# A table of expert visits made ahead of the third block's keys by values, and a ring of twelve places for first-layer weights

## The chip, the core and the metric

The kernel runs on one core of a Trainium2 chip. The metric is the device time of one execution in microseconds (us); lower is better. TensorE does the matrix products (PE in the rows, PEld for its weight loads), VectorE (DVE) and ScalarE (ACT) the elementwise work, GpSimd (POOL) elementwise work and the transfers that scatter by index, and SyncE (SP) issues the plain transfers.

## The reference

A block of a transformer on 2048 tokens (8 batches of 256) with 128 channels, all in float32: a layer norm, then the sum of the input, a linear attention and a mixture of eight experts of which each token uses two.

```python
xn = layernorm(x)
# attention: 16 heads of 8 channels, phi(z) = elu(z) + 1
Q, K, V = xn @ Wq, xn @ Wk, xn @ Wv
Kv = sum over l of phi(K)[l, m] * V[l, n]        # per batch and head
K1 = sum over l of phi(K)[l, m]
att = (phi(Q) @ Kv) / (phi(Q) @ K1 + 1e-6) @ Wo
# experts
probs = softmax(xn @ gate_w.T + gate_b)
vals, idx = top_k(probs, 2)
h = relu(xn @ w1[e] + b1[e]);  y = h @ w2[e] + b2[e]
ffn = sum over the two chosen e of vals * y[e]
out = x + att + ffn
```

## The kernel before

The 2048 tokens are 16 tiles of 128, and four tiles are a block of the attention stage. All engines run programs written out by hand; each engine takes its instructions in that order, and semaphores tie them together. Nothing is scheduled by a planner, so the order of the calls in each engine's block is the order on the chip.

**The first stage** (to about 46.5 us) has the layer norm, the projections, the attention and the routing. Every token has an unordered pair of experts. A matrix product with ones (`rank_rows`) ranks the tokens by pair; `pair_starts` and `places` on VectorE turn that into each token's slot in the sorted order, `slot`. GpSimd then scatters the normalised rows, tile by tile, into a buffer in DRAM (`dispatch`, line 455, 16 scatters), and afterwards SyncE loads the sorted rows back as five groups `xs` (`load_rows`, line 373). `load_rows` waits until all 16 scatters have landed (`dispatched`).

**The table of visits.** A sorted tile meets only some experts. The second stage makes NI = 59 visits, each a pair of a sorted tile and an expert, with places to spare. Which tile and which expert each visit has is worked out on the chip: four small instructions on VectorE (`visits`, lines 698 to 707) find the pairs that meet, a product on TensorE (`order_visits`, line 964) numbers them, two instructions on VectorE (`order_visits`, lines 711 and 713) make a one-hot matrix, a product on TensorE (`make_table`, line 968) picks the offsets, and VectorE writes `table` (`keep_table`, line 718). SP, PE and DVE read offsets from the table into registers (`offsets_of`, the TENSOR_LOADs of line 343).

**The second stage** runs over the visits. For visit i, `first_product` (line 1062) multiplies the first weights of the visit's expert by the transposed rows, ScalarE adds the bias and takes the relu into `h` (line 556), `second_product` (line 1075) multiplies by the second weights, all of which stand in SBUF, and VectorE adds the gated result to `acc` (line 803). TensorE transposes the sorted rows ahead of that (`transpose_rows`, line 1045). When a tile's last visit is done, GpSimd adds the tile to the output by index (`give_back`, line 471). A first weight is 129 KB, and `load_w1` (line 380) brings it into place i % NW of the ring `w1_now`; load i waits until the relu of visit i - NW has read its place. SP issues the first NW loads once `table` is there, then the five loads of `xs`, then the other weight loads, with the four stores of the base result (`store_base`, line 368) between them.

The attention stage's names, for the steps below: `finish_k`, `mask_kv`, `divide`, `finish_q` (VectorE: phi of K, the per-head mask on keys by values, the division, phi of Q), `late_gates` (gate values of tiles 8 to 15), `keys_values` (line 980), `numerator` (1001), `project_q` (958), `transpose_att` (1012), `project_out` (1026 and 1031). The number in brackets is the block, 0 to 3.

Of the kernel before, what the change touches and what calls it, by code (L numbers as in the profile page):

```python
# [15 lines left out]
P = 128  # L16
# [61 lines left out]
def linear_attention_with_pair_sorted_experts(nc, x, ident_in_dram, wkvg, wq, wo, gate_b, w1b, w2, b2_blocks, consts,  # L78
# [5 lines left out]
    NBLK = T // 4  # L84
# [9 lines left out]
    LOADS, AHEAD = 8, 3  # L94
    BOUND = visits_bound(T)
    NI = BOUND[-1]
    NH, NHP, NYP, NW = 4, 3, 3, 6
    assert D == P and R == 2 and NBLK == 4 and E == 8 and NP == E * (E - 1) // 2
    assert sorted_dram.shape == (T * P, ROW)

# [14 lines left out]
    with ExitStack() as ctx:  # L115
# [92 lines left out]
        vg_four = [banks[:, i:i + 2, 0:R * (D + E)].rearrange("p b (r n) -> p b r n", r=R) for i in (2, 6, 2, 6)]  # L208
        k_ps = [banks[:, i, :].rearrange("p (t d) -> p t d", t=4) for i in (4, 1, 0, 5)]
        rank_ps = banks[:, 5, 0:(T + 1) * NP].rearrange("p (t c) -> p t c", c=NP)  # L210
        order_ps = banks[:, 6, 0:1]
        table_ps = banks[0:3, 6, P:P + NI]
        kv_ps = [banks[:, i, :] for i in (6, 7, 6, 6)]
        num_ps = [banks[:, 2:4, :] if k % 2 == 0 else banks[:, 0:2, :] for k in range(NBLK)]
        gatesT_ps = banks[0:4 * E, 5, :]
# [100 lines left out]
        def blk_cols(k):  # L316
            return slice(k * BW, (k + 1) * BW)
# [23 lines left out]
        def offsets_of(engine, row, i, top):  # L341

            return nc.values_load_multi_w_load_instructions(
                table[row:row + 1, i:min(i + LOADS, NI)], engines=[engine], min_val=0, max_val=top,
                skip_runtime_bounds_check_because="sums of one-hot picks from a table of offsets")[1]
# [3 lines left out]
        @block.sync  # L349
        def _(sp):  # L350
            def load_x(i):
                a, b = PARTS[i]
                sp.dma_start(x_tok[:, a:b, :].rearrange("p (b r) d -> p b r d", r=R),
                             x_view[:, a // R:b // R]).then_inc(x_in[i], 16)

            for i in range(len(PARTS)):
                load_x(i)
            sp.dma_start(cst[:], consts).then_inc(consts_in, 16)
            sp.dma_start(gate_bias[:], gate_b.partition_broadcast(P)).then_inc(gate_b_in, 16)
            sp.dma_start(wq_f[:], wq).then_inc(wq_in, 16)  # L360
            sp.dma_start(wo_f[:], wo).then_inc(wo_in, 16)
            sp.dma_start(b2_f[:], b2_blocks).then_inc(b2_in, 16)
            sp.dma_start(w2_all[:], w2).then_inc(w2_in, 16)

            def store_base(k):

                sp.wait_ge(res_done, k + 1)
                sp.dma_start(out_view[:, 2 * k:2 * k + 2],
                             res[:, blk_tiles(k), :].rearrange("p (b r) d -> p b r d", r=R)).then_inc(base_out, 16)

            def load_rows(n):
                a, b = XGROUPS[n]
                sp.dma_start(xs[:, a * ROW:b * ROW].rearrange("p (s c) -> p s c", c=ROW), sorted_view[:, a:b, :]
                             ).then_inc(xs_in[n], 16)

            def load_w1(i, woff):

                if i >= NW:
                    sp.wait_ge(h_done, KC * (i - NW + 1))
                sp.dma_start(w1_now[:, i % NW, :], w1b[:, bass.ds(woff, WROW)]).then_inc(w1_in[i % NW], 16)  # L380

            sp.wait_ge(table_done, 1)
            woffs = offsets_of(mybir.EngineType.SP, 0, 0, W_TOP)
            for i in range(NW):
                load_w1(i, woffs[i])
            sp.wait_ge(dispatched, 16 * T)
            for n in range(len(XGROUPS)):
                load_rows(n)
            for i in range(NW, NI):
                if i % LOADS == 0:  # L390
                    woffs = offsets_of(mybir.EngineType.SP, 0, i, W_TOP)
                load_w1(i, woffs[i % LOADS])
                if NW < i <= NW + NBLK:
                    store_base(i - NW - 1)
            sp.wait_ge(out_written, 16 * T)
# [207 lines left out]
        def _(dve):  # L603
# [61 lines left out]
            def choose(half):  # L665

                ts = LATE if half else EARLY
                dve.wait_ge(idxk_done, pairs_known(ts.stop - 1))
                nc.vector.tensor_tensor(chosen[:, ts], expert_keys.unsqueeze(1).unsqueeze(1).to_broadcast([P, 8, TOP, E]),
                                        idxk[:, ts, :].unsqueeze(3).to_broadcast([P, 8, TOP, E]), ALU.is_equal  # L670
                                        ).then_inc(chosen_done, 1)
# [59 lines left out]
            def late_gates():  # L731
                dve.wait_ge(exp_dve_done, 1)
                nc.vector.reduce_sum(expsum[:, LATE], expd[:, LATE, :], AX_X).then_inc(gate_step, 1)
                dve.wait_ge(gate_step, 1)
                nc.vector.reciprocal(rexpsum[:, LATE], expsum[:, LATE]).then_inc(gate_step, 1)
                dve.wait_ge(gate_step, 2)
                nc.vector.tensor_tensor(gate2[:, LATE, :], expd[:, LATE, 0:TOP],
                                        rexpsum[:, LATE].unsqueeze(2).to_broadcast([P, 8, TOP]), ALU.mult
                                        ).then_inc(gate_step, 1)
                dve.wait_ge(gate_step, 3)  # L740
                dve.wait_ge(chosen_done, 2)
                nc.vector.tensor_tensor(gated[:, LATE], chosen[:, LATE],
                                        gate2[:, LATE, :].unsqueeze(3).to_broadcast([P, 8, TOP, E]), ALU.mult
                                        ).then_inc(gate_step, 1)
                dve.wait_ge(gate_step, 4)
                nc.vector.tensor_tensor(xrow[:, LATE, D + 1:D + 1 + E], gated[:, LATE, 0, :], gated[:, LATE, 1, :], ALU.add
                                        ).then_inc(row_dve_done, 1)
                dve.wait_ge(gated_done, 1)
                nc.vector.tensor_tensor(gates[:], gated[:, :, 0, :], gated[:, :, 1, :], ALU.add).then_inc(gates_done, 1)
# [8 lines left out]
            def finish_q(k):  # L758

                dve.wait_ge(qexp_done, 2 * k + 2)  # L760
                nc.vector.scalar_tensor_tensor(out=qf[:, blk_cols(k)], in0=qf[:, blk_cols(k)], scalar=1.0,
                                               in1=q_relu[:, blk_cols(k)], op0=ALU.min, op1=ALU.add).then_inc(qf_done, 1)
# [82 lines left out]
            finish_k(2)  # L845
            divide(0)
            finish_q(1)
            choose(1)
            late_gates()
            mask_kv(2)  # L850
            finish_k(3)
            divide(1)
            finish_q(2)
            mask_kv(3)
            finish_q(3)
            visits()
            divide(2)
            order_visits()
            divide(3)
            keep_table()  # L860
            residual(0)
            residual(1)
            residual(2)
# [17 lines left out]
        def _(pe):  # L881
# [65 lines left out]
            def project_q(k):  # L947

                if k == 0:
                    pe.wait_ge(wq_in, 16)  # L950
                    pe.wait_ge(v_done, 6)
                elif k == 1:
                    pe.wait_ge(kexp_done, 2)
                elif k == 2:
                    pe.wait_ge(att_done, 2)
                else:
                    pe.wait_ge(kvmask_done, 2)
                nc.tensor.matmul(q_ps[k], wq_f[:], xT[:, blk_cols(k)], start=True, stop=True).then_inc(q_done, 1)  # L958

            def order_visits():  # L960

                pe.wait_ge(table_step, 4)
                pe.wait_ge(kvmask_done, NBLK)
                nc.tensor.matmul(order_ps, before, visited[:], start=True, stop=True).then_inc(order_done, 1)

            def make_table():
# [98 lines left out]

            def second_product(i, woff):
                pe.wait_ge(h_done, KC * (i + 1))
                if i == 0:
                    pe.wait_ge(table_done, 1)
                elif i < NYP:  # L1070
                    pe.wait_ge(res_done, NBLK - NYP + 1 + i)
                else:
                    pe.wait_ge(acc_done, i - NYP + 1)
                for c in range(KC):
                    last = nc.tensor.matmul(y_ps[i % NYP], h[:, i % NH, c, :],  # L1075
                                            w2_all[:, bass.ds(woff + c * D, D)],
                                            start=(c == 0), stop=(c == KC - 1))
                last.then_inc(l2_done, 1)
# [26 lines left out]
            keys_values(2)  # L1105
            project_k(3)
            numerator(1)
            transpose_att(0)
            project_q(2)
            keys_values(3)  # L1110
            project_q(3)
            transpose_gates()
            numerator(2)
            numerator(3)
            transpose_att(1)
            order_visits()
            project_out(0)
            make_table()
            transpose_att(2)
            project_out(1)  # L1120
            transpose_att(3)
            project_out(2)
            pe.wait_ge(table_done, 1)
            toffs = offsets_of(mybir.EngineType.PE, 1, 0, T_TOP)
            woffs = offsets_of(mybir.EngineType.PE, 0, 0, W_TOP)
            project_out(3)
# [62 lines left out]
```

## Time and profile before

| | us |
|---|---|
| median of 3 runs (lowest to highest) | 113.93 (113.03 to 114.43) |
| span of the profiled execution, the time that the profile gives for it | 113.1 |
| TensorE busy in the span | 98.2 (87%) |
| ScalarE, VectorE, GpSimd busy | 61.7, 55.8, 50.5 |

The rows come from one profiled execution. Its span runs from the first to the last instruction; a row's time stands from the span's start. A line such as "[1.11 <-DMA w_now<-in_w1b]" says that the engine stood idle for 1.11 us before the row's instructions and what ended that.

### The profile page before, as it was taken

Reading aid. Unit: us, or ns where it says so; the run is one execution under the profiler, and the core shown is the slowest. Engines: PE = TensorE matmul, PEld = TensorE weight load, DVE = VectorE, ACT = ScalarE, POOL = GpSimd, SP = SyncE. Lnnn points to the kernel's source line nnn. Section 1 sums busy time; section 2 is a strip of 40 time slices with the busy share of each in tenths; the row PEclk is TensorE's granted clock in tenths of the full one; section 3 lists DMA queues with packets and bytes.
Section 4 is the critical chain, followed back from the end, with each engine's and each line's share of the span. In section 5 each row is a group of like instructions: output and inputs, shape, how many; then the busy total and the mean of one; then the engine's idle time right before and its main releaser. Section 6 shows DMA issues by size and latency. Waiting matters only on the chain.

```text
span 113.1 us, 2881 instructions
## 1 busy us (share of the span) xinstructions
PE 98.2 (87%) x770; PEld 89.8 (79%) x770; DVE 55.8 (49%) x222; ACT 61.7 (55%) x175; POOL 50.5 (45%) x61
## 2 busy tenths in 40 slices
PE   6948796999998999789969999999799999999600
PEld 6937675697777889579958999999799999999500
DVE  0898589799979932303423333334333333433400
ACT  4369796733662121156735676776467767666200
POOL 5026402577777684110005005051423558787870
PEclk9999999999999999999999999999999999999996
DMA  3996000012111147888873646658747787994522
GB/s 95 298 319 245 9 6 0 0 66 62 50 53 50 54 123 231 214 231 269 261 217 103 127 136 163 169 148 172 148 121 163 159 174 165 198 168 66 46 23 23
DMA packets 16704, 15.06 MB, mean 133 GB/s; under 512 B 1937, under 2 KB 16273, under 8 KB 16561
## 3 DMA queue, kind: packets, MB, share of 16 engines
q1 hardware_dynamic: 13584, 12.50, 37.9%
q0 software_dynamic: 2816, 2.18, 13.7%
q10 hardware_dynamic: 288, 0.20, 0.6%
q8 instruction: 7, 0.11, 0.4%
q14 instruction: 9, 0.07, 0.2%
HBM read 11.64 MB, written 3.23 MB: 131 GB/s over the span
## 4 chain that ended last, share of the span: by engine, by line
PE 61%; DMA 11%; DVE 8%; ACT 6%; issue 4%; SPq 3%; POOLq 2%; POOL 1%; DVEq 0%
PE banks L1062 19%; PE banks L1075 18%; DMA w_now<-in_w1b 9%; PE banks L980 4%; PE banks L1031 4%; PE banks L1026 4%; PE banks L1001 3%; ACT xrow L508 2%; DMA x_tok<-in_x 2%; PE banks L913 2%; PE banks L1012 2%; POOLq L115 2%; PE banks L925 2%; PE banks L958 2%; POOL out L471 1%
## 5 line engine op out<-in xcount | busy, mean ns | idle before, releaser
L556 ACT ACTIVATE h<-banks,w_now 128x128 f32<-128x128 f32 x118 | 36.8, 364 | 20.4 <-PE banks L1062 20.1
L471 POOL DMA_INDIRECT out<-acc,token x16 | 25.0, 1562 | 33.5 <-DVE acc L803 32.3
L803 DVE SCALAR_TENSOR_TENSOR acc<-banks,xs,acc 128x128 f32 x59 | 20.7, 351 | 37.9 <-PE banks L1075 37.4
L1062 PE MATMUL banks<-xsT,w_now 128*128 x236 | 36.5, 278 | 1.9 <-DMA w_now<-in_w1b 1.7
L1075 PE MATMUL banks<-w_all,h 128*128 x236 | 36.0, 277 | 0.2 <-DVE acc L803 0.2
L1062 PEld LDWEIGHTS banks<-xsT,w_now 128*128 128x128 f32 x236 | 31.0, 192 | 2.8 <-issue 2.7
L1075 PEld LDWEIGHTS banks<-w_all,h 128*128 128x128 f32 x236 | 30.9, 192 | 0.6 <-issue 0.5
L455 POOL DMA_INDIRECT sorted_dram<-xrow,slot x16 | 16.2, 1011 | 5.4 <-issue 4.3
L540 ACT COPY attT<-banks 128x512 f32<-128x512 f32 x4 | 2.3, 585 | 7.2 <-PE banks L1012 7.2
L913 PE MATMUL banks<-wkvg_f,xT 128*128 128x136 f32 x32 | 4.8, 289 | 1.6 <-ACT xT L514 1.5
L980 PEld LDWEIGHTS banks<-vext,kf 128*128 128x128 f32 x32 | 4.1, 190 | 2.7 <-DVE kf L755 2.7
L913 PEld LDWEIGHTS banks<-wkvg_f,xT 128*128 128x128 f32 x32 | 4.0, 190 | 2.2 <-issue 1.5
L885 PE MATMUL banks<-ones 128*128 128x128 f32 x22 | 4.7, 405 | 1.0 <-POOL ones L400 1.0
L790 DVE TENSOR_TENSOR res<-banks,x_tok 128x512 f32<-128x512 f32 x4 | 2.7, 686 | 5.3 <-PE banks L1031 5.3
L885 PEld LDWEIGHTS banks<-ones 128*128 128x128 f32 x22 | 4.5, 315 | 1.0 <-POOL ones L400 1.0
L610 DVE BATCH_NORM_STATS2 stats<-x_tok 128x6 f32<-128x128 f32 x16 | 3.7, 278 | 3.2 <-DMA x_tok<-in_x 3.2
L1001 PE MATMUL banks<-kv,qf 128*128 128x144 f32 x32 | 4.7, 291 | 0.5 <-issue 0.5
L980 PE MATMUL banks<-vext,kf 128*128 128x144 f32 x32 | 4.7, 296 | 0.2
L1001 PEld LDWEIGHTS banks<-kv,qf 128*128 128x128 f32 x32 | 4.1, 190 | 0.9 <-issue 0.9
L530 ACT ACTIVATE kf<-banks 128x512 f32<-128x512 f32 x4 | 2.4, 592 | 4.4 <-PE banks L925 4.4
L1031 PE MATMUL banks<-wo_f,attT 128*128 128x128 f32 x32 | 4.6, 288 | 0.0
L1026 PE MATMUL banks<-b_f,gatesT 32*128 32x128 f32 x32 | 4.6, 283 | 0.0
(99 smaller groups left out, 107.8 us busy)
## 6 DMA issues: line engine op xcount, KB each, us to landing
w_now<-in_w1b SPq DMA_DIRECT2D x59, 129.0 KB, 2.8
w_all<-in_w SPq DMA_DIRECT2D x1, 1032.0 KB, 7.0
out<-res SPq DMA_DIRECT2D x4, 256.0 KB, 3.3
xs<-sorted_dram SPq DMA_DIRECT2D x3, 276.0 KB, 4.5
x_tok<-in_x SPq DMA_DIRECT2D x3, 256.0 KB, 4.4
xs<-sorted_dram SPq DMA_DIRECT2D x2, 138.0 KB, 2.4
x_tok<-in_x SPq DMA_DIRECT2D x2, 128.0 KB, 2.4
sorted_dram<-xrow,slot POOLq DMA_INDIRECT x16, 2.4
```

The source lines that it names most:

```text
L455: nc.gpsimd.indirect_dma_start(out=sorted_dram, out_offset=bass.IndirectOffsetOnAxis(ap=slot[:, t:t + 1], axis=0), in_=xrow[:, t, :], in_o ...
L471: nc.gpsimd.indirect_dma_start(out=out_rows, out_offset=bass.IndirectOffsetOnAxis(ap=token[:, s:s + 1], axis=0), in_=acc[:, s * D:(s + 1) ...
L556: nc.scalar.activation(h[:, i % NH, c, :], h_ps[i % NHP][:, c * P:(c + 1) * P], ACT.Relu, bias=w1_now[:, i % NW, H + c:H + c + 1]).then_in ...
L803: nc.vector.scalar_tensor_tensor(out=mine, in0=y_ps[i % NYP], scalar=xs[:, bass.ds(goff, 1)], in1=mine, op0=ALU.mult, op1=ALU.add).then_in ...
L885: last = nc.tensor.matmul(where, ones[:], ones[:], start=True, stop=True)
L913: last = nc.tensor.matmul(vg_four[b // 2][:, b % 2, r, :], xT[:, (R * b + r) * P:(R * b + r + 1) * P], wkvg_f[:, D:KVG], start=True, stop= ...
L980: last = nc.tensor.matmul(kv_ps[k][:, 256 * b:256 * b + NV], kf[:, t, :], vext[:, t, :], start=(r == 0), stop=(r == 1))
L1001: last = nc.tensor.matmul(num_ps[k][:, j // 2, (j % 2) * NV:(j % 2 + 1) * NV], qf[:, t * P:(t + 1) * P], kv[:, t // 2, :], start=True, sto ...
L1026: nc.tensor.matmul(wo_ps[k][:, j * P:(j + 1) * P], gatesT[:, k * P:(k + 1) * P], b2_f[:, j * P:(j + 1) * P], start=(j == 0), stop=False)
L1031: last = nc.tensor.matmul(wo_ps[k][:, j * P:(j + 1) * P], attT[:, t * P:(t + 1) * P], wo_f[:], start=False, stop=(j == 3))
L1062: last = nc.tensor.matmul(h_ps[i % NHP][:, c * P:(c + 1) * P], w1_now[:, i % NW, c * P:(c + 1) * P], xsT[:, bass.ds(toff, P)], start=True, ...
L1075: last = nc.tensor.matmul(y_ps[i % NYP], h[:, i % NH, c, :], w2_all[:, bass.ds(woff + c * D, D)], start=(c == 0), stop=(c == KC - 1))
```

## The change

Three things. First, the table of visits is made earlier: VectorE's `visits` moves from behind `finish_q(3)` to ahead of `choose(1)`, its `order_visits` and `keep_table` to both sides of `mask_kv(2)`; TensorE's `order_visits` moves to behind `numerator(1)` and `make_table` to behind `project_q(2)`, ahead of `keys_values(3)`. Second, the two small products write to free columns of PSUM bank 7 and not to bank 6, so that `order_visits` loses its wait for all four masks, and `project_q(3)`, which overwrites bank 7, now waits for `table`. Third, the ring `w1_now` has twelve places and not six; SP issues twelve loads, with a second read of the table after the eighth, once `table` is there.

```diff
-    NH, NHP, NYP, NW = 4, 3, 3, 6
+    NH, NHP, NYP, NW = 4, 3, 3, 12
...
-        order_ps = banks[:, 6, 0:1]
-        table_ps = banks[0:3, 6, P:P + NI]
+        order_ps = banks[:, 7, NV:NV + 1]
+        table_ps = banks[0:3, 7, 256 + NV:256 + NV + NI]
...
             sp.wait_ge(table_done, 1)
-            woffs = offsets_of(mybir.EngineType.SP, 0, 0, W_TOP)
             for i in range(NW):
-                load_w1(i, woffs[i])
+                if i % LOADS == 0:
+                    woffs = offsets_of(mybir.EngineType.SP, 0, i, W_TOP)
+                load_w1(i, woffs[i % LOADS])
...
             finish_q(1)
+            visits()
             choose(1)
             late_gates()
+            order_visits()
             mask_kv(2)
+            keep_table()
             finish_k(3)
...
             finish_q(3)
-            visits()
             divide(2)
-            order_visits()
             divide(3)
-            keep_table()
...
                     pe.wait_ge(kvmask_done, 2)
+                    pe.wait_ge(table_done, 1)
...
                 pe.wait_ge(table_step, 4)
-                pe.wait_ge(kvmask_done, NBLK)
...
                 pe.wait_ge(h_done, KC * (i + 1))
-                if i == 0:
-                    pe.wait_ge(table_done, 1)
-                elif i < NYP:
+                if 0 < i < NYP:
                     pe.wait_ge(res_done, NBLK - NYP + 1 + i)
-                else:
+                elif i >= NYP:
                     pe.wait_ge(acc_done, i - NYP + 1)
...
             numerator(1)
+            order_visits()
             transpose_att(0)
             project_q(2)
+            make_table()
             keys_values(3)
...
-            pe.wait_ge(table_done, 1)
```

On TensorE, before, from `numerator(1)` (the first row) to `make_table` (the last); `visited` and `is_visit` mark the two small products:

```order
L1001 MATMUL banks<-kv,qf 128x144 x4
L1012 MATMUL banks<-ident,att 128x128 x4
L958 MATMUL banks<-xT,wq_f 128x512
L980 MATMUL banks<-vext,kf 128x144 x4
L958 MATMUL banks<-xT,wq_f 128x512
L988 MATMUL banks<-ident,gates 32x128 x4
L1001 MATMUL banks<-kv,qf 128x144 x8
L1012 MATMUL banks<-ident,att 128x128 x4
L964 MATMUL banks<-visited,cst 128x1
L1026 MATMUL banks<-b_f,gatesT 128x128 x4
L1031 MATMUL banks<-wo_f,attT 128x128 x4
L968 MATMUL banks<-is_visit,cst 3x59
```

On TensorE, now, from the same `numerator(1)`:

```order
L1002 MATMUL banks<-kv,qf 128x144 x4
L965 MATMUL banks<-visited,cst 128x1
L1013 MATMUL banks<-ident,att 128x128 x4
L960 MATMUL banks<-xT,wq_f 128x512
L969 MATMUL banks<-is_visit,cst 3x59
L981 MATMUL banks<-vext,kf 128x144 x4
L960 MATMUL banks<-xT,wq_f 128x512
L989 MATMUL banks<-ident,gates 32x128 x4
L1002 MATMUL banks<-kv,qf 128x144 x8
```

Both small products now stand ahead of `keys_values(3)` (the product out of `vext` and `kf`).

On VectorE, before, from `choose(1)` to `finish_k(3)`, which gives `keys_values(3)` its input:

```order
L669 TENSOR_TENSOR chosen<-cst,idxk 128x128
L733 TENSOR_REDUCE expsum<-expd 128x8
L735 RECIPROCAL rexpsum<-expsum 128x8
L737 TENSOR_TENSOR gate<-expd,rexpsum 128x16
L742 TENSOR_TENSOR gated<-chosen,gate 128x128
L746 TENSOR_TENSOR xrow<-gated 128x8x8
L749 TENSOR_TENSOR gates<-gated 128x128
L766 TENSOR_TENSOR kv<-banks,cst 128x288
L755 SCALAR_TENSOR_TENSOR kf<-kf,k_relu 128x512
```

On VectorE, now, from the last instruction of `visits` but one to the same `finish_k(3)`:

```order
L705 SCALAR_TENSOR_TENSOR meets<-overlap,cst 128x28
L708 TENSOR_REDUCE visited<-meets 128x1
L670 TENSOR_TENSOR chosen<-cst,idxk 128x128
...
L747 TENSOR_TENSOR xrow<-gated 128x8x8
L750 TENSOR_TENSOR gates<-gated 128x128
L712 COPY order<-banks 128x1
L714 TENSOR_SCALAR is_visit<-cst,order,visited 128x59
L767 TENSOR_TENSOR kv<-banks,cst 128x288
L719 TENSOR_SCALAR table<-banks,cst 3x59
L756 SCALAR_TENSOR_TENSOR kf<-kf,k_relu 128x512
```

All seven instructions of the table now stand ahead of `finish_k(3)`, four of them ahead of `choose(1)` and the last behind `mask_kv(2)`.

## Rows read from the trace of the kernel before

**Rows 1.** The page's head: the span of the profiled execution.
```profile
span 113.1 us, 2881 instructions
```

**Rows 2.** Busy time by stretch: PE, PEld, DVE, ACT, POOL, granted clock, DMA share, GB/s.
```profile
46.80:60.00 13.20, 11.22 (x90) 10.28 (x91) 4.19 (x11) 7.29 (x24) 0.92 (x5) 1.00 0.79 233
60.00:75.00 15.00, 15.00 (x135) 14.93 (x135) 5.62 (x16) 10.06 (x33) 3.88 (x3) 1.00 0.57 144
```

**Rows 3.** Timeline of PE: start, length, line, operation, count, idle before and releaser.
```profile
46.82 0.78 PE L1045 MATMUL banks<-ident,xs 128*128 128x128 f32 x4 [0.34 <-issue]
...
49.44 0.66 PE L1045 MATMUL banks<-ident,xs 128*128 128x128 f32 x4 [0.45 <-DMA xs<-sorted_dram]
...
56.19 0.61 PE L1075 MATMUL banks<-w_all,h 128*128 x4
57.91 0.71 PE L1062 MATMUL banks<-xsT,w_now 128*128 x4 [1.11 <-DMA w_now<-in_w1b]
...
60.27 0.62 PE L1062 MATMUL banks<-xsT,w_now 128*128 x4
...
79.18 0.61 PE L1075 MATMUL banks<-w_all,h 128*128 x4
80.38 0.71 PE L1062 MATMUL banks<-xsT,w_now 128*128 x4 [0.59 <-DMA w_now<-in_w1b]
```

**Rows 4.** Tile `w1_now`: issue of its loads to landing.
```profile
DMA to landing us min/median/max: 2.1/2.8/5.2
```

**Rows 5.** Timeline of SP's transfers.
```profile
40.25 2.88 SPq L380 DMA_DIRECT2D w_now<-in_w1b  x6
44.31 2.51 SPq L373 DMA_DIRECT2D xs<-sorted_dram  x5
```

**Rows 6.** Timeline of POOL: the last scatter, the first rows back, the last give-back but one.
```profile
40.89 0.96 POOL L455 DMA_INDIRECT sorted_dram<-xrow,slot  x1 [0.30 <-issue]
...
46.79 0.19 POOL L462 CAST token<-xs 128x2 uint32<-128x2 f32 x1 [3.12 <-DMA xs<-sorted_dram]
...
106.38 1.56 POOL L471 DMA_INDIRECT out<-acc,token  x1 [0.44 <-DVE acc L803]
```

**Rows 7.** Timeline of DVE: the third block and the table.
```profile
28.06 0.28 DVE L669 TENSOR_TENSOR chosen<-cst,idxk 128x128 f32<-128x128 f32 x1
...
29.66 0.45 DVE L766 TENSOR_TENSOR kv<-banks,cst 128x288 f32<-128x288 f32 x1
30.02 0.68 DVE L755 SCALAR_TENSOR_TENSOR kf<-kf,k_relu 128x512 f32<-128x512 f32 x1
...
34.62 0.23 DVE L698 TENSOR_SCALAR ends_in<-start_of,cst 128x28 f32<-128x28 f32 x1
...
35.50 0.22 DVE L775 TENSOR_SCALAR den<-banks 128x64 f32<-128x64 f32 x1
...
37.19 0.31 DVE L713 TENSOR_SCALAR is_visit<-cst,order,visited 128x59 f32<-128x59 f32 x1
...
38.99 0.27 DVE L718 TENSOR_SCALAR table<-banks,cst 3x59 int32<-3x59 f32 x1
```

**Rows 8.** Timeline of PE: the third block and the two small products.
```profile
29.30 0.60 PE L1012 MATMUL banks<-ident,att 128*128 128x128 f32 x4
...
30.75 1.25 PE L980 MATMUL banks<-vext,kf 128*128 128x144 f32 x8
...
34.81 1.22 PE L1001 MATMUL banks<-kv,qf 128*128 128x144 f32 x8 [0.53 <-issue]
...
36.30 0.28 PE L964 MATMUL banks<-visited,cst 128*128 128x1 f32 x2
...
38.68 0.27 PE L968 MATMUL banks<-is_visit,cst 128*3 128x59 f32 x2
```

**Rows 9.** Line 455, the 16 scatters: issue to landing.
```profile
DMA to landing us min/median/max: 2.3/2.4/3.4
```

**Rows 10.** DMA issues from 39 to 44 us: operation, count, median us to landing.
```profile
sorted_dram<-xrow,slot POOLq DMA_INDIRECT x3, 3.1
```

More of the change, by code:

```diff
@@ L1115, in _ @@
             transpose_att(1)
-            order_visits()
             project_out(0)
-            make_table()
             transpose_att(2)
```

## The prediction

> **What bounds the kernel now.** I read the page's head first, then the busy time by stretch, then the timeline of TensorE with the idle time before each piece, and last the timelines of the engines that feed it around 30 us and 45 us.
>
> The span is 113.1 us [rows 1]. In the second stage TensorE is the bound: between 60 and 75 us it is busy for 15.00 of 15.00 us with 135 matmuls, 0.111 us each, so a group of four (one half of a visit) takes 0.444 us and a visit 0.89 us [rows 2]. The 59 visits are 52.4 us of such work, which the change doesn't touch. It can only move the holes in it. The timeline shows two that belong to the weight ring, both ended by a first weight's landing: 1.11 us before 57.91 and 0.59 us before 80.38 [rows 3]. They cost more than the bare waits. From the group at 56.19 to the one at 60.27 are five groups, due in 5 x 0.444 = 2.22 us; they take 4.08, so 1.86 us are lost: the late visit comes out of step with the relu and the accumulation behind it, and the next groups run late too. At the second place, the group behind 79.18 was due at 79.62 and came at 80.38, 0.76 late, and is itself 0.10 longer than its neighbours (0.71 beside 0.61): 0.86 us. Together 2.72 us.
>
> The first stage ends for another reason. TensorE comes to the sorted rows at 46.82 after 0.34 us without work [rows 3], since the first group of `xs` landed just then: GpSimd, which reads it too, starts at 46.79 [rows 6]. That group was issued at 44.31 [rows 5], when the last scatter, issued at 40.89 [rows 6], had landed. So here the scatter queue of GpSimd sets the time, TensorE is 0.34 us early, and the table is not on the path at all except through what SP does with it. TensorE waits once more, 0.45 us before 49.44, for the third group of rows [rows 3].
>
> **The change part by part.** *The ring of twelve.* A load may now be issued six visits earlier, 6 x 0.89 = 5.4 us more lead. The longest time from issue to landing is 5.2 us, the median 2.8 [rows 4]. Twelve places give a load up to 11 visits, nearly 10 us, so even the longest arrives with some 4 us in hand. It needs no more bytes: still 59 loads. I take both holes as gone, -2.72 us; the least I would allow is the bare waits, -1.70.
>
> *The table, VectorE's side.* `visits` is four instructions from 34.62 to 35.50, 0.88 us [rows 7]. They now stand ahead of `choose(1)`, which began at 28.06; `choose(1)` and `late_gates` take from there to 29.66, 1.60 us, and so end at 28.06 + 0.88 + 1.60 = 30.54. The order copy, a small one like that at 35.50 (0.22), adds 0.2 and the one-hot is written 0.31 later: 31.05. `late_gates` also releases the scatters of tiles 8 to 15, now by 30.54 at the latest. The last scatter starts at 40.89 and they stand 1.26 us apart (0.96 of work, 0.30 between [rows 6]), so the ninth, seven steps earlier, starts at about 32.1. That is covered, with 1.5 us over.
>
> *TensorE's side.* The order product (0.28 us) goes in at 29.30, ahead of `transpose_att(0)`, and what stood between 29.30 and 30.75 is done by 31.03 at the latest [rows 8]. The table product waits for the one-hot until about 31.08, is done at 31.35, and VectorE, which has run `mask_kv(2)` (0.36 us) meanwhile, keeps the table from 31.40 (0.27 us). Behind `keep_table` on VectorE is queued `finish_k(3)`, and for that TensorE waits with `keys_values(3)`. `finish_k(3)` starts at about 31.6 and takes 0.68 [rows 7]: `keys_values(3)` starts at about 32.33 where it started at 30.75 [rows 8], 1.58 us later. This is the wait that the change adds. TensorE stands idle for about 1.3 us of it.
>
> Nothing in between swallows that: `project_q(3)` follows `keys_values(3)`, ScalarE's exponentials and `finish_q(3)` follow that, and `numerator(3)` waited for them already (0.53 us before 34.81 [rows 8]). So `numerator(3)` is 1.58 us later too. The new wait of `project_q(3)` for the table (31.67) costs nothing, since `keys_values(3)` ahead of it starts later than that. Behind `numerator(3)`, the two products are gone, 0.28 and 0.27 us that lap over a little: 0.5 us [rows 8], and VectorE's 0.88 us of `visits` are gone ahead of `divide(2)`, so that VectorE doesn't hold TensorE there. TensorE ends the first stage at 46.48 (46.82 less 0.34) + 1.58 - 0.5 = 47.55, and the table is there at 31.67 and not 39.26 (38.99 + 0.27 [rows 7]).
>
> *SP.* It issued six loads in 2.88 us, 0.48 each, the first about 1 us after the table [rows 5, 7]. Twelve and a second read of the table (about 0.6 us) take 6.4 us from 32.7: they are out by 39.1, landed by about 42 and SP waits for the scatters as before. They no longer run beside the last scatter and the first loads of `xs`. The base stores keep their place by visits: they follow loads NW + 1 to NW + 4, which wait for the relus of visits 1 to 4 in either kernel.
>
> *Where the delay meets the second stage.* The first rows were there at 46.79 [rows 6], and nothing holds them longer. TensorE now comes at 47.55, 0.73 us later than 46.82. The first transposes and the first two visits took from 46.82 to 49.44, 2.62 us, with the 0.45 us wait for the third group of rows inside, and the first four transposes took 0.78 where four without a wait take 0.44 [rows 3, 2]. With the rows there, 2.62 - 0.45 - 0.34 = 1.83 us: 49.38, against 49.44. So the stall that the table makes in the third block falls almost wholly into time that was spent waiting for the rows: -0.06 us. If none of these waits shortened it would be +0.73; if the last scatter and the rows land up to 0.5 us earlier, nothing more is won, since TensorE is then the later one; a shorter stall in the third block (TensorE's and VectorE's hand-overs overlapping better) could give -0.4.
>
> *The end.* The give-backs at the end stand 1.86 us apart when GpSimd never rests (1.56 of work, 0.30 between), and the last tiles have two visits each, 1.79 us. The last but one waited 0.44, not 0.30, for the accumulation [rows 6]: the tail is within 0.14 us of being GpSimd's. This holds nothing back: the holes lie ahead of it, and the whole tail moves forward with the visits.
>
> *Sum.* -2.72 - 0.06 = -2.8 us: the span would be 110.3 us. The span is 0.8 us under the median of the runs, 113.93; the trace doesn't say why, and I take the difference off the median: **111.1 us**, 2.5% less. The bounds are -2.72 - 0.4 = -3.1 and -1.70 + 0.73 = -1.0: 110.8 to 112.9.
>
> **The rivals.** *The loads hold up the scatters (slower).* All twelve loads now run beside about seven scatters, where before six ran beside two. If the scatters are stretched, the rows come late and the first stage gets longer. Before, the scatters land in 2.4 us, and those issued between 39 and 44 us, beside weight loads, in 3.1, at most 3.4 [rows 9, 10]; but GpSimd's own issue stayed at 0.96 us at 40.89 [rows 6], so the queue's pace didn't suffer, only the landing. This agrees with what the Trainium skill says ("DMA: Bandwidth & Descriptors", section "Issuing engines are not separate DMA queues"): transfers started by SP and by GpSimd run on the same 16 DMA engines and interleave. By that rule the early loads are not free; by the rows they cost the rows nothing, as they are landed before the last scatter is issued. The price if GpSimd is slowed: at the pace of its slowest, the 1.86 us of a give-back in place of 1.26, eight scatters are 0.6 us later each, 4.8 us. The rows then come at 51.6 and the second stage starts 4.8 us late; less 2.72 this is +2.1: 116.0 us. It turns the sign from 0.34 us a scatter on (2.72 / 8). Chance of ending slower by over 2%: 7 in 100; a milder form, 0.1 to 0.3 us a scatter, only takes the gain away and is in the next rival's class.
>
> *The holes stay (no change).* If the loads were late because the DMA engines had not the rate, a longer ring would only move the wait. Then only -0.06 is left: 113.9 us. For it speaks that the first hole lies in the stretch with a DMA share of 0.79 at 233 GB/s; against it that between 60 and 75 us the engines are at 0.57 and 144 GB/s, which is what one load for each 0.89 us needs (129 KB / 0.89 us = 145 GB/s), without a hole [rows 2]. Twelve early loads also take six of 129 KB out of the busy stretch. With the milder form above: 20 in 100.
>
> *The third block costs more (small gain).* If the chain one-hot, product, table, `finish_k(3)` has longer hand-overs, or the start of the second stage keeps its 2.62 us, the delay is not absorbed: +0.73 to +1.2 us, hence -2.0 to -1.5: 111.9 to 112.4 us, within 2%. 15 in 100.
>
> **How the numbers follow.** The forecast has 58 in 100, at 111.1 us. The holes' staying has 20, the costly third block 15, the slowed scatters 7. All of the forecast's core is faster by over 2% (under 111.65 us), so the chances are 0.58 faster, 0.35 within 2%, 0.07 slower; 2% is about what a measurement of this kernel can tell from no change. The range takes in the bounds, 110.8 to 112.9, and at each end 0.7 us, half of the 1.4 us by which the runs of the kernel before differ, which reaches into the case in which the holes stay: 110.1 to 113.6 us.
>
> **What would show it right or wrong.** `keys_values(3)` should start near 32.3 us, with about 1.3 us of idle TensorE ahead of it, released by VectorE's `kf`. The table should be there near 31.7, the twelve loads issued by about 39, and the scatters still 1.26 us apart, with the last issued at 40.9. TensorE should come to the sorted rows near 47.5 without a wait for `xs`, and its fifth piece from there, the transposes of the third group, should start near 49.4. No group of the second stage should wait for a first weight. The granted clock was 1.00, the 2.4 GHz level, in the stretch with the 1.11 us hole [rows 2], so the idle time in the third block should leave it there. It would be wrong if the scatters came further apart, if a wait for a weight stood anywhere behind 50 us, or if the second stage started later than 48.5.

## The result and the profile after

The changed kernel takes 112.66 us (112.53 to 113.17, 4 runs), the kernel before, on the same chip, 114.18 us (113.03 to 114.65, 4 runs): ratio 0.9875, 95% interval 0.9827 to 0.9924. That is about 1.4 us or 1.25% faster: half of the forecast 2.8 us, and under the 2% that the forecast's main case stood for. In two later sets of runs the changed kernel gave 0.9884 and 0.988. All ratios here leave out runs more than 1.5% above the fastest of their kernel, and since the kernel before scatters that far by itself, some of its longer runs are left out too.

Each run lists its span, and its time is always 1.8 us more. So the profiled execution of before, with its span of 113.1 us [rows 1], took about 114.9 us, 0.7 above the median of its runs. The profiled execution of the changed kernel has this page:

```profile
span 111.0 us, 2880 instructions
```

It is the execution of 112.77 us. From trace to trace the gain is 2.1 us. TensorE in the third block and at the start of the visits:

```profile
29.47 0.28 PE L965 MATMUL banks<-visited,cst 128*128 128x1 f32 x2
...
31.22 0.27 PE L969 MATMUL banks<-is_visit,cst 128*3 128x59 f32 x2
32.44 1.25 PE L981 MATMUL banks<-vext,kf 128*128 128x144 f32 x8 [0.96 <-DVE kf L756]
...
36.49 1.22 PE L1002 MATMUL banks<-kv,qf 128*128 128x144 f32 x8 [0.53 <-issue]
...
47.55 0.60 PE L1046 MATMUL banks<-ident,xs 128*128 128x128 f32 x4
48.54 1.15 PE L1063 MATMUL banks<-xsT,w_now 128*128 x8 [0.39 <-issue]
49.65 0.66 PE L1046 MATMUL banks<-ident,xs 128*128 128x128 f32 x4
...
102.65 1.60 PE L1074 MATMUL banks<-w_all,h 128*128 x12
```

This answers [rows 8] and [rows 3]. `keys_values(3)` is at 32.44 where it was at 30.75, held by phi of K (0.96 us of idle TensorE, where about 1.3 were forecast; the granted clock stayed at 1.00 between 30 and 34 us), and `numerator(3)` at 36.49 where it was at 34.81. TensorE comes to the rows at 47.55 and waits for none of them; the third group starts at 49.65, beside 49.44 before. From there on no piece waits for a first weight. The whole list of TensorE's waits behind 46 us, where before two lines of first weights stood:

```profile
PE banks L1063 <- issue: 0.4, 1, 0.4
```

VectorE, to be read against [rows 7]:

```profile
30.85 0.31 DVE L714 TENSOR_SCALAR is_visit<-cst,order,visited 128x59 f32<-128x59 f32 x1
31.08 0.45 DVE L767 TENSOR_TENSOR kv<-banks,cst 128x288 f32<-128x288 f32 x1
31.52 0.27 DVE L719 TENSOR_SCALAR table<-banks,cst 3x59 int32<-3x59 f32 x1
31.72 0.67 DVE L756 SCALAR_TENSOR_TENSOR kf<-kf,k_relu 128x512 f32<-128x512 f32 x1
```

The transfers of SP, the last scatter and the first rows, against [rows 5] and [rows 6]; each engine's timeline in a fence of its own, with the loads' landing first:

```profile
DMA to landing us min/median/max: 2.1/2.9/5.3
```

```profile
32.78 6.52 SPq L380 DMA_DIRECT2D w_now<-in_w1b  x12
44.17 2.51 SPq L373 DMA_DIRECT2D xs<-sorted_dram  x5
```

```profile
41.32 0.96 POOL L456 DMA_INDIRECT sorted_dram<-xrow,slot  x1 [0.30 <-issue]
...
46.55 0.19 POOL L463 CAST token<-xs 128x2 uint32<-128x2 f32 x1 [2.45 <-DMA xs<-sorted_dram]
...
49.66 0.19 POOL L463 CAST token<-xs 128x4 uint32<-128x4 f32 x1 [2.49 <-DMA xs<-sorted_dram]
...
106.00 1.56 POOL L472 DMA_INDIRECT out<-acc,token  x1 [0.30 <-issue]
```

The loads are as slow to land as before (median 2.9, longest 5.3 us; [rows 4] 2.8 and 5.2); only nobody waits for them. They are issued from 32.78 to 39.30. The scatters keep their pace but for the ninth, which takes 1.25 us where it took 0.95. The rows land 0.24 us earlier than before.

### The profile page after: what moved, and what is told of

The parts are those of the page before. It is cut to its first block, busy times and chain, and to the rows that moved or that the text cites. A ratio compares the mean times of both kernels' runs of the same rounds, so it can differ in the third digit from the quotient of the medians.

```text
span 111.0 us, 2880 instructions
## 1 busy us (share of the span) xinstructions
PE 97.1 (88%) x770; PEld 89.2 (80%) x770; DVE 55.8 (50%) x222; ACT 62.0 (56%) x175; POOL 50.8 (46%) x61
## 3 DMA queue, kind: packets, MB, share of 16 engines
q0 software_dynamic: 2816, 2.18, 13.7%
## 4 chain that ended last, share of the span: by engine, by line
PE 69%; DVE 14%; DMA 4%; ACT 3%; issue 3%; POOLq 2%; POOL 1%; SPq 1%; DVEq 0%
PE banks L1063 25%; PE banks L1074 23%; PE banks L1032 4%; PE banks L1027 4%; DMA x_tok<-in_x 4%; PE banks L981 3%; PE banks L1002 2%; ACT xrow L509 2%; PE banks L914 2%; PE banks L1046 2%; DVE kf L756 2%; POOLq L115 2%; DVE stats L611 1%; POOL out L472 1%; DVE idx L648 1%
## 5 line engine op out<-in xcount | busy, mean ns | idle before, releaser
L886 PE MATMUL banks<-ones 128*128 128x128 f32 x22 | 4.2, 372 | 1.0 <-POOL ones L401 1.0
L886 PEld LDWEIGHTS banks<-ones 128*128 128x128 f32 x22 | 4.0, 283 | 1.0 <-POOL ones L401 1.0
```

Source lines behind the costliest of these rows:

```text
L886: last = nc.tensor.matmul(where, ones[:], ones[:], start=True, stop=True)
```

## The experiments

For the readings below, one measure of the second stage: from the start of the transposes of the third group (49.65 here) to the start of the last long piece of TensorE (102.65) it is 53.00 us in the changed kernel and 55.44 in the kernel before (49.44 to 104.88). What a kernel has over 53.0 is called its **excess**: 2.44 us in the first trace of before. The excess counts every delay of the visits, and not only the waits for first weights.

Theory A: the ring is the whole gain, and the holes for first weights change from one execution to the next, the profiled one having large ones. Theory B: the holes always cost 2.7 us, and the early table costs something that the trace doesn't show.

**First set: before again, and the two parts apart.**

e0, no edit. 

> The kernel before, unchanged, in more executions. Theory A (the holes in the profiled execution were larger than in most): the span varies by over 1 us between executions, most spans lie under 113.1 us (near 112.4, as the time less 1.8 us, which is what lies around the span in the runs of the changed kernel), and in the trace the two holes for first weights lose less than 2.7 us, about 2.0. Theory B (the holes are 2.7 us always, and the early table costs more than the trace shows): spans near 113.1 us, holes of 2.7 us again.

Measured: 115.92 us, ratio to the other copy 1.0148 (1.0058 to 1.0238); span 113.8, third group at 51.09, one hole for a first weight, excess 1.45 us (51.09 to 105.54). The spans of this set's executions differ by 3.2 us (112.1 to 115.3) and the hole is smaller, as theory A has it. But theory A also said that most spans lie under 113.1 us, and here most lie above. Nor was it expected that a copy differs from itself by 1.5%; that is taken up with i1.

e1, the ring alone:

```diff
-    NH, NHP, NYP, NW = 4, 3, 3, 6
+    NH, NHP, NYP, NW = 4, 3, 3, 12
...
-            for i in range(NW):
+            for i in range(6):
                 load_w1(i, woffs[i])
...
-            for i in range(NW, NI):
+            for i in range(6, NI):
```

> The ring of twelve alone: table, PSUM places and first six loads as before; loads 6 to 11 are issued behind the loads of the rows, without a wait. No delay in the third block, so the visits start as before. Theory A: no hole, 112.4 to 112.7 us, as the changed kernel or up to 0.3 us better, and the times lie within 0.7 us of each other. Theory B: the holes give their full 2.7 us, 111.5 us, 1.2 us better than the changed kernel.

Measured: 113.52 us, ratio 0.9896 (0.9827 to 0.9965). Its waits of TensorE behind 46 us:

```profile
PE banks L1045 <- DMA xs<-sorted_dram: 1.2, 2, 0.8
PE banks L1045 <- issue: 0.4, 1, 0.4
```

No first weight among them; excess 0.06 (50.47 to 103.53). The times themselves missed both theories' ranges, and lie 1.5 us apart where 0.7 were expected; the kernel before is longer here too (median 115.06 us), so the ratio is what compares. It is that of the changed kernel within the intervals: the ring alone has the whole gain, and theory B's 1.2 us on top are not there.

e2, the early table alone: the changed kernel with

```diff
-    NH, NHP, NYP, NW = 4, 3, 3, 12
+    NH, NHP, NYP, NW = 4, 3, 3, 6
```

> The early table alone, with the ring of six. The third block is delayed by 1.6 us as in the changed kernel and the third group of rows starts about 0.2 us later than before. Theory A: the holes stay (six places, as long a landing), 114.0 to 114.5 us, no change from before. Theory B: the hidden price of the early table shows alone, 115.3 us. A third way: the early first loads take the load of the DMA engines out of the first hole's stretch and the first hole shrinks; then 113.2 us.

Measured: 115.41 us, ratio 1.0054 (1.0008 to 1.0100). TensorE comes to the rows at 48.27, the third group starts at 50.26, a hole of 0.70 us for a first weight stands at 57.35, excess 2.18. Alone the early table brings nothing, and the hole stays. The time is theory B's number, but beside the 115.06 us of the kernel before it is only 0.5% more, and a copy differed from itself by 1.5%: a price of the table is not shown by it. Nor does the later start show one: the first scatter, which no edit touches, begins at 22.00 us in this trace and at 21.27 in that of the changed kernel.

e3, the ring with the late table and all twelve loads ahead of the rows: e1 with SP's loop as in the changed kernel. 

> The ring of twelve with the late table, and all twelve loads ahead of the rows. SP needs 12 x 0.48 us and a second table read from 40.2 us: the first load of rows goes out near 46.7 and not 44.3, the rows land 2.4 us later or more, since the loads run beside them. Under either theory worse than the ring alone by 2 to 3 us: 114.5 to 115.5 us. It says what the early table is worth to the ring.

Measured: 117.22 us, ratio 1.0245 (1.0155 to 1.0335). SP's timeline:

```profile
40.45 6.46 SPq L380 DMA_DIRECT2D w_now<-in_w1b  x12
46.96 2.55 SPq L373 DMA_DIRECT2D xs<-sorted_dram  x5
```

The rows go out 2.7 us later than in [rows 5], and TensorE stands idle 3.77 us before it gets them. That accounts for some 3 us; the loss against the ring alone is 3.7, beyond the 2 to 3 expected. The rest shows in the clock:

```profile
50.47 1.09 PE L1046 MATMUL banks<-ident,xs 128*128 128x128 f32 x4 [3.77 <-issue]
51.73 2.07 PE L1063 MATMUL banks<-xsT,w_now 128*128 x8 [0.18 <-issue]
```

```profile
50.00:52.00 2.00, 1.36 (x5) 0.89 (x6) 0.34 (x1) 0.37 (x1) 0.56 (x3) 0.50 1.06 309
```

The last fence is read as [rows 2]. The granted clock was 1.00 up to 48 us, fell during the long idle time to 0.50, the 1.2 GHz level, and was back at 1.00 from 55 us; in between the same pieces take 1.09 and 2.07 us that take 0.60 and 1.15 in the changed kernel. So twelve loads ahead of the rows need the early table; the ring doesn't, if only six go ahead.

**Second set: is the third block's delay absorbed, and is there a better version?**

g1, the changed kernel. 

> The changed kernel, unchanged, beside the ring alone on one chip. If the third block's delay is absorbed by the wait for the rows (as predicted), it equals the ring alone within 0.3 us and is 1.2 to 1.5 us under the kernel before. If the delay costs what the table alone lost (0.6 us), it is 0.6 us slower than the ring alone.

g4, the ring alone. 

> The ring of twelve alone again, for the comparison on the same chip: 1.2 us under the kernel before, as the first time (ratio 0.990); no wait for a first weight, two or three waits for rows of 0.3 to 0.8 us between 46 and 51 us.

Measured: g1 112.79 us, ratio 0.9884 (0.9833 to 0.9934); g4 113.08 us, ratio 0.9879 (0.9826 to 0.9932). They are equal within the intervals, which are 0.6 us either way: the 1.6 us that the table costs in the third block are not seen at the end. The first rows and the third group on GpSimd, g1:

```profile
46.97 0.19 POOL L463 CAST token<-xs 128x2 uint32<-128x2 f32 x1 [2.88 <-DMA xs<-sorted_dram]
...
49.44 0.19 POOL L463 CAST token<-xs 128x4 uint32<-128x4 f32 x1 [1.79 <-DMA xs<-sorted_dram]
```

and g4:

```profile
47.65 0.19 POOL L462 CAST token<-xs 128x2 uint32<-128x2 f32 x1 [3.33 <-DMA xs<-sorted_dram]
...
50.45 0.19 POOL L462 CAST token<-xs 128x4 uint32<-128x4 f32 x1 [1.68 <-DMA xs<-sorted_dram]
```

The rows come 0.7 and 1.0 us earlier in g1. Of this 0.47 us stand ahead of the first scatter already (21.27 and 21.74 us) and have nothing to do with the edits. The rest may come of the early loads: from the start of the last scatter to the first rows it is 4.6 to 5.8 us in the four traces with the table early, and 5.8 to 6.2 in those of the kernel before and of the rings with six or eight loads ahead of the rows. TensorE, late by its own wait, meets the rows at 47.54 (g1), and without that wait at 47.68 (g4).

g2, the table in gaps (ring of twelve, eight loads ahead of the rows):

```diff
             mask_kv(3)
+            visits()
             finish_q(3)
-            visits()
+            order_visits()
             divide(2)
-            order_visits()
-            divide(3)
             keep_table()
+            divide(3)
...
             numerator(2)
+            order_visits()
             numerator(3)
             transpose_att(1)
-            order_visits()
-            project_out(0)
             make_table()
+            project_out(0)
```

> The ring of twelve, eight loads ahead of the rows and four behind them, and the table made in gaps: visits in VectorE's 0.84 us of idle time ahead of finish_q(3), the order product in TensorE's 0.53 us ahead of numerator(3), the table kept behind divide(2). keys_values(3) starts at 30.8 as before, TensorE comes to the rows near 46.4 and the table is there near 36.9. If the rows' landing is what starts the second stage, this is no faster than the ring alone, 1.2 to 1.5 us under the kernel before; if the third block's delay counts, it is 0.6 us under the changed kernel.

g3, beside that the third and fourth group, with their copies, two visits later:

```diff
-                if i == 1:
+                if i == 3:
                     transpose_rows(2)
-                if i == 4:
+                if i == 6:
                     transpose_rows(3)
```

> As the table in gaps, and the third group of rows is transposed behind visit 3 and not visit 1, the fourth behind visit 6 and not visit 4, with their copies two visits later. The 0.35 to 1.5 us that TensorE waits for the third group goes; only the first groups' landing is waited for. 0.4 to 1.0 us under the table in gaps and under the changed kernel: the version that should beat both. If the start is bound by something else, it equals them.

Measured: g2 113.69 us, ratio 0.9863 (0.9788 to 0.9938), TensorE idle 0.93 us until the first rows at 48.00; g3 112.71 us, ratio 0.987 (0.9823 to 0.9917). Neither differs from the changed kernel beyond the intervals; g3's expected 0.4 to 1.0 us did not come. What TensorE doesn't wait for in the third block or for the third group, it waits for at the first rows, 0.57 us in g3. The landing of the rows starts the second stage in g2, g3 and g4; in g1 the rows are there 0.57 us before TensorE.

**Third set: how large are the holes, and what closes them?**

h1, h2 and h3, no edit. 

> One more look at the kernel before. From its third group of rows to the last long TensorE piece the visits take 53.0 us in every kernel with twelve places; the excess over that is what the holes cost. Theory A: the excess differs from execution to execution (2.44 us in the first trace, 1.45 in the second), mean about 1.5, and the time follows the excess and the start of the third group. Theory B: the excess is always near 2.4.

 

> As the look before it: theory A, an excess between 0 and 2.5 us that differs from the others; theory B, near 2.4 us.

 

> As the look before it: theory A, an excess between 0 and 2.5 us that differs from the others; theory B, near 2.4 us.

Measured: 115.68, 115.28 and 115.59 us; spans 113.9, 113.5 and 113.8; excess 2.71, 1.91 and 2.25 us. They vary, but their mean of 2.3 is not theory A's 1.5, and they are no outliers: the other copy ran from 113.85 to 117.13 us beside them. With these three alone theory A would be in doubt.

h4, the ring alone as in e1, with eight places. 

> The ring alone with eight places: two visits or 1.8 us more lead than six. The bare waits of the holes were 0.6 to 1.1 us. If the holes are a matter of lead, eight places close them as twelve do, and the time is that of the ring alone, ratio 0.985 to 0.992. If the loads lack rate, the holes stay and the ratio is 1.0.

Measured: 113.07 us, ratio 0.9855 (0.9800 to 0.9910), no wait for a first weight, excess -0.06. Two more places are enough: the holes were a matter of lead.

**Fourth set: copies, and what makes the first hole.**

i1, no edit. 

> The kernel before as a second copy beside itself on one chip. If a copy differs from the other as the first repeat did (1.5%, beyond its interval), the ratio lies outside 0.995 to 1.005 again, and a difference of under 1% between two kernels says nothing by one comparison. If that was chance, the ratio is 1.00 within 0.5%.

Measured: 114.25 us, ratio to the other copy 1.0019 (0.9983 to 1.0055). So e0's 1.5% was no property of a copy but, as it seems, a draw of executions. And this profile fell on a short execution of the kernel before, 112.80 us, span 111.0:

```profile
46.79 0.81 PE L1045 MATMUL banks<-ident,xs 128*128 128x128 f32 x4 [0.30 <-issue]
47.80 1.15 PE L1062 MATMUL banks<-xsT,w_now 128*128 x8 [0.20 <-issue]
48.79 0.65 PE L1045 MATMUL banks<-ident,xs 128*128 128x128 f32 x4
...
55.97 0.71 PE L1062 MATMUL banks<-xsT,w_now 128*128 x4 [0.73 <-ACT h L556]
```

The first rows come at the same time as in [rows 3] (46.79), but the third group needs no wait, and no wait in the whole stage is put down to a first weight. Its longest load fits that, 3.8 us where [rows 4] has 5.2:

```profile
DMA to landing us min/median/max: 2.1/2.4/3.8
```

Two waits, of 0.73 and 0.24 us, are put down to the relu, and that can't be right. The product at 55.97 is visit 8's; it needs the relu of visit 5, which ended at 53.67, and its weight, which had landed by 53.60 by the trace's semaphores. But at visits 8, 16 and so on TensorE's own queue reads eight offsets out of `table`, and this read took 1.58 us, where the median of the sixteen in this trace is 0.60:

```profile
L343 PEldq TENSOR_LOAD <-table x1: 1580/1580/1580, 54.0 to 54.0; - x1
```

The product starts some 0.45 us behind the end of the read, and so does the one of the second wait, at visit 56. About 0.9 us of this trace's excess of 1.07 (48.79 to 102.86) lies at the first of these reads and not at a weight. A deeper ring doesn't reach that: in g4, with twelve places, 0.27 us are lost at visit 8 behind such a read of 1.12 us.

Compare the same place in h1, which took 115.68 us:

```profile
49.90 0.66 PE L1045 MATMUL banks<-ident,xs 128*128 128x128 f32 x4 [0.62 <-DMA xs<-sorted_dram]
...
58.40 0.71 PE L1062 MATMUL banks<-xsT,w_now 128*128 x4 [1.15 <-DMA w_now<-in_w1b]
```

i2, the changed kernel once more. 

> The changed kernel a third time, in the same call. Against the first copy of before a ratio of 0.984 to 0.992 (0.9875 and 0.9884 before); against the second copy, if copies differ, up to 1% lower: 0.975 to 0.985. The spread of its times stays within 1.2 us, that of before is 2 us or more, since its holes change from one execution to the next.

Measured: 113.11 us, ratio 0.988 (0.9841 to 0.9919). Its times lie within 1.7 us, more than the 1.2 expected, those of before beside it within 4.4. No wait for a first weight, excess -0.01.

i3, before with later base stores:

```diff
-                if NW < i <= NW + NBLK:
-                    store_base(i - NW - 1)
+                if 14 <= i < 14 + NBLK:
+                    store_base(i - 14)
```

> The kernel before with the four base stores (1 MB) issued behind loads 14 to 17 and not behind loads 7 to 10, all else as it was, ring of six. If the first hole comes of the stores and the rows moving beside the weight loads, it goes or shrinks under 0.4 us, and the excess of the second stage falls from 1.5 to 2.7 us to under 1.2: ratio 0.988 to 0.995. If six places are too few for the ordinary landing, the hole stays where it was: ratio 1.0. A third way: the hole moves to the visits behind the stores.

Measured: 114.92 us, ratio 0.9995 (0.9942 to 1.0048). The profiled execution, a long one of 116.01 us, has no hole near 58 us; its TensorE waits 0.72 us for a first weight at 67.99, 0.51 at 80.37 and 0.55 at 101.92. Its excess is 3.59 us (49.44 to 106.03), where under 1.2 were expected: it is the third way that came. The stores are now issued from 57.55 to 62.02. The landing of the loads issued between 60 and 64 us, before and then here:

```profile
DMA to landing us min/median/max: 2.1/2.1/2.1
```

```profile
DMA to landing us min/median/max: 4.9/5.0/5.1
```

Between 53 and 57 us, where the stores were before, it is the other way: 4.2 to 5.2 us before and 2.8 here. So the slow loads, and the first hole with them, go where the stores go. What the rows add was not tried, and the holes at 80.37 and 101.92 have no store beside them; with six places nothing is won. The Trainium skill ("DMA: Bandwidth & Descriptors", section "Issuing engines are not separate DMA queues") says that transfers started by ScalarE, SyncE or GpSimd run on the same 16 DMA engines and interleave, whoever starts them. The trace agrees in that these loads of 2.1 us take 5.0 beside stores; both are SP's, so that the starter makes no difference is not shown here.

## Why the prediction was wrong, point by point

**The sum's largest term, the holes at -2.72 us, was mis-sized.** The mechanism held: they were for want of lead, and twelve places (eight too) close them. But 2.72 is what one execution lost, an execution of about 114.9 us, and I took it off the median of 113.93. The prediction saw the 0.8 us between span and median, left it unexplained and took the sum off the median all the same; but a run's time is always 1.8 us more than its span, so the profiled execution was a long one, and its holes belonged to it. Off its own time the same sum gives 114.9 - 2.8 = 112.1 us, 0.55 under the 112.66 measured. In six traces of before the excess is 2.44, 1.45, 2.71, 1.91, 2.25 and 1.07 us, and of the last only some 0.2 us can be the ring's. So a gain of 2.7 was a draw from the upper end of a range that goes from about 0.2 to 2.7. What the middle of it is, these six don't settle: the ratios say 1.4 us, the medians of all runs, in the three sets that hold both kernels, 1.5, 1.8 and 1.2.

**The rest, 0.55 us, is two smaller terms.** From the first rows to the third group I took 1.83 us; it was 2.10 (47.55 to 49.65), so -0.06 became +0.21. Most of this is a misreading: I set the 0.78 us that the first four transposes take from start to end against 0.44, which is the distance from one group's start to the next; four of them unhindered take 0.60 (the row at 47.55). Nor does their length matter: the first product starts 1.0 us behind the first transpose in either trace (46.82 and 47.84, 47.55 and 48.54). Where no wait for rows stands between, the stretch is 1.98 to 2.00 us (g1, i1, e2). The last 0.1 us is the third group's landing, at 49.66 on GpSimd; I had said that nothing holds TensorE there once the first rows are in. And the visits gained 2.44 from trace to trace and not 2.72: the changed kernel has small delays of 0.1 us at other places, which the count of two holes left out.

**The table, right.** Forecast and measured: one-hot written 31.05 and 31.16, table 31.67 and 31.79, `keys_values(3)` 32.33 and 32.44, TensorE at the rows 47.55 and 47.55. The delay is absorbed within what was measured, as g1 beside g4 shows.

**SP and the scatters, nearly.** The loads were out at 39.3 (39.1 forecast). They were not all landed by 42, as I had it: the slowest of the twelve took 4.5 us, to about 43.5, and nobody waited for it. The last scatter started at 41.32, against 40.89, of which 0.18 stands already ahead of the first (21.27 and 21.09). The remaining 0.25 us come with the one longer scatter, far below the 2.7 that the rival of slowed scatters needed to turn the sign. Nor did the holes stay, nor the third block cost more.

**The end.** The last give-backs on GpSimd now stand 1.86 us apart throughout; the last starts at 106.00, before at 108.24. The tail moved forward with the visits, as said.

## What to carry to other kernels

A stall that comes of a transfer's landing is not a constant of the kernel: its size in one trace is a draw, and the sum must be set against that execution's own time, or read from several traces. A deeper ring takes away a stall that comes of too short a lead, and two places more did as much as six here. A wait that a profile puts down to an engine is to be held against the program: if what that engine gave was long there, something else ended the wait. Work moved into a wait that another resource sets (here the rows out of GpSimd's scatters) is free up to that wait: here neither it nor its removal showed.

## What had not been expected of the hardware

Time less span is 1.8 us in every execution of every kernel here. The first scatter, ahead of all that was edited, starts anywhere from 21.04 to 22.04 us in the traces, so a microsecond between two traces can be there before the change begins. The same program, with the same order and the same data, ran from 112.80 to 118.24 us over 93 runs, the changed kernel from 112.28 to 114.05 over 22, and one comparison of the kernel before with itself gave 1.0148 with an interval of 1.0058 to 1.0238, the next 1.0019. So the interval from a few executions was too narrow for this program; three sets that agree (0.9875, 0.9884, 0.988) say more. That the slow first weights behind the first hole are those beside the stores is shown by i3; why the slowest land in 3.8 us in one execution and in 5.5 in another is open, and so is what made one read of eight offsets take 1.58 us and not 0.6.
